# Moving four small steps to other rounds of a merged two-attention turn

## The edit

In the turn's lists: the memory attention's division (`mcore.divide`) goes from round 1 to the end of round 0; the low part of its keys (`keys_low`) from the head of round 2 to the end of round 1; the input quantizer's clip from round 2 to round 1 on VectorE, and its conversion to bfloat16 (`qx.scalar`) from round 2 to round 1 on ScalarE; the memory's layer norm one round later on VectorE and two rounds later on GpSimd. In the opening, the quantizer's first steps for sequence 1 move from turn -2 to just before turn -1, and TensorE's wait for GpSimd's clearing of buffers goes from before turn -2 to after the sum of the weights.

```diff
@@ GpSimd's turn
-                    if g == 1 and live(m - 2):
-                        mln.gpsimd(pool, m - 2)
...
-                    if g == 3 and live(m + 2):
-                        norm_power(m + 2)
-                        mask_row_of(m + 2, p)
+                    if g == 3:
+                        if live(m - 2):
+                            mln.gpsimd(pool, m - 2)
+                        if live(m + 2):
+                            norm_power(m + 2)
+                            mask_row_of(m + 2, p)
@@ ScalarE's turn
+                    if g == 1 and live(s + 2):
+                        qx.scalar(act, s + 2)
                     if g == 2:
-                        if live(s + 2):
-                            qx.scalar(act, s + 2)
@@ VectorE's turn
                     if g == 1:
-                        if live(m - 1):
-                            mcore.divide(dve, m - 1, o)
                         if live(s - 1):
                             output(s - 1)
+                        if live(s + 2):
+                            qx.clip(dve, s + 2)
                     if g == 2:
...
-                        if live(m + 1):
-                            keys_low(m + 1)
...
                     if g == 3:
-                        if live(s + 3):
+                        if live(s + 3) and late(t, -1):
                             quantize_x(s + 3, o)
...
-                    if g == 2 and live(s + 2):
-                        qx.clip(dve, s + 2)
                     if g == 3:
                         if live(m + 2):
                             norm_mean(m + 2)
+                        if live(m - 2):
+                            mln.vector_end(dve, m - 2)
                         if live(m - 1):
                             gate_output(m - 1, o)
                             memory_sum(m - 1)
...
                         if live(s - 1):
                             core.divide(dve, s - 1, o)
+                        if live(m - 1):
+                            mcore.divide(dve, m - 1, o)
                         if live(m + 1):
                             low(nTl[o][:, :], bank[1][:, :], nTh[o][:, :], n_high, m + 1, n_low)
-                    if g == 1 and live(m - 2):
+                    if g == 1 and live(m + 1):
+                        keys_low(m + 1)
+                    if g == 2 and live(m - 2):
                         mln.statistics(dve, m - 2)
-                    if g == 2 and live(m - 2):
-                        mln.vector_end(dve, m - 2)
@@ VectorE's opening
             dve.wait_ge(mask_done, 1)
+            quantize_x(1, 1)
             turn(-1, 1)
@@ TensorE's opening
-            pe.wait_ge(mcore.diag.sem, 6)
             turn(-2, 0)
             pe.wait_ge(wsummed, 5)
             pe.matmul(bank[1][:, 0:4], ones[:, :], wsum[:, :], start=True, stop=True).then_inc(wtotal, 1)
+            pe.wait_ge(mcore.diag.sem, 6)
             turns(turn, pe, -1)
```

## The program it belongs to

```python
def _L1_attn_ref(x, Wq, Wk, Wv, Wo):            # "b": 16 heads of 32
    q, k, v = (bitlinear(x, W) for W in (Wq, Wk, Wv))      # 8-bit rows, ternary weights
    q, k = apply_rope(q, cos, sin), apply_rope(k, cos, sin)
    p = softmax(where(causal, -inf, q @ k.T * scale))
    return bitlinear(p @ v, Wo)
def _L1_xattn_ref(hidden_states, memory_tokens, memory_mask, norm_w, wq, wk, wv, wo, wg):   # "c"
    x = rmsnorm(hidden_states, norm_w)
    attn = softmax(where(mask, (x @ wq.T) @ (memory_tokens @ wk.T).T * scale, -inf))
    return sigmoid(x @ wg.T) * ((attn @ (memory_tokens @ wv.T)) @ wo.T)
x = _layernorm(x + _L1_attn_ref(x, ...))
x = _layernorm(x + _L1_xattn_ref(x, ctx_2048, mask, ...))
```

## The kernel as it stood

| what | value |
|---|---|
| median of three runs | 3149.8 us |
| profiled execution | 3151.56 us, span 3149.8 us |
| TensorE matmul busy, whole span | 2825.4 us, 90% |
| VectorE / ScalarE / GpSimd busy | 61% / 50% / 38% |
| first input transpose of the merged stage | at 1577.2 us |
| last memory-query product of the stage begins | about 2186 us |

### Its profile

One profiled execution on the slowest core, in us unless ns is written; L12 is line 12 of the kernel. 1 busy time (PEld: TensorE's weight loads), 2 busy tenths in 40 slices (PEclk: granted clock), 3 DMA queues, 4 the chain that ended last, 5 costly groups with the idle time before them and its releaser, 6 DMA issues. The chain is left out here.

```text
span 3149.8 us, 50595 instructions
## 1 busy us (share of the span) xinstructions
PE 2825.4 (90%) x17570; PEld 1631.4 (52%) x17570; DVE 1925.0 (61%) x3595; ACT 1587.7 (50%) x3635; POOL 1212.2 (38%) x1234
## 2 busy tenths in 40 slices
PE   6789887999999999699868888888679999999998
PEld 4676763555555555344336555555534444444443
DVE  5788977887787887677467888874532222222224
ACT  7999965655555655554267776664322122212211
POOL 3888967654454553143332111111412222122211
PEclk8999998999999999899969999999789999999999
DMA  4111113000000000300020000000100000000001
GB/s 156 49 45 42 48 40 109 28 8 4 7 7 4 7 4 1 137 24 1 29 89 18 15 14 17 18 15 14 50 14 31 31 31 1 31 32 31 1 1 54
DMA packets 35088, 99.04 MB, mean 31 GB/s; under 512 B 4933, under 2 KB 9413, under 8 KB 31686
## 3 DMA queue, kind: packets, MB, share of 16 engines
q1 hardware_dynamic: 34886, 96.46, 9.1%
HBM read 87.79 MB, written 4.46 MB: 29 GB/s over the span
## 5 line engine op out<-in xcount | busy, mean ns | idle before, releaser
L945 DVE TENSOR_TENSOR m_prod<-m_bank,m_gated 128x512 f32<-128x512 f32 x96 | 66.4, 692 | 506.9 <-ACT m_gated L776 506.9
L720 POOL TENSOR_TENSOR m_aTl<-m_prod,m_aTh 128x512 bf16<-128x512 f32 x96 | 110.9, 1155 | 673.8 <-ACT m_aTh L778 673.8
L1926 POOL TENSOR_TENSOR s_state<-s_state,s_ct 128x512 f32<-128x512 f32 x256 | 326.7, 1303 | 83.5 <-DVE s_state L2101 81.4
L2101 DVE TENSOR_TENSOR_SCAN s_state<-s_decay,s_psd 128x512 f32<-128x512 f32 x256 | 301.9, 1209 | 67.9 <-PE s_psd L2246 34.3
L776 ACT ACTIVATE m_gated<-m_bank 128x512 f32<-128x512 f32 x96 | 57.2, 596 | 549.4 <-PE m_bank L1037 549.4
L1035 PE MATMUL m_bank<-m_xTh,m_wh 128*128 128x512 bf16 x768 | 291.8, 380 | 0.0
L1036 PE MATMUL m_bank<-m_xTl,m_wh 128*128 128x512 bf16 x768 | 291.8, 380 | 0.0
L1037 PE MATMUL m_bank<-m_xTh,m_wl 128*128 128x512 bf16 x768 | 291.8, 380 | 0.0
L2246 PE MATMUL s_psd<-ident,s_v 128*128 128x128 f32 x1024 | 165.0, 286 | 41.8 <-DVE s_state L2101 21.1
L2002 ACT ACTIVATE s_decay<-s_dt,s_nega 128x508 f32<-128x508 f32 x256 | 181.7, 711 | 19.6 <-DVE s_state L2101 19.5
L2015 ACT ACTIVATE s_v<-s_uT,s_bT 128x512 f32<-128x512 f32 x256 | 182.3, 713 | 1.1 <-PE s_psd L2246 1.0
(11 more groups left out here) (512 smaller groups left out, 8097.3 us busy)
## 6 DMA issues: line engine op xcount, KB each, us to landing
m_stage<-in_moe_w_dram SPq DMA_DIRECT2D x8, 2352.0 KB, 9.4
s_ct<-ssm_bc SPq DMA_DIRECT2D x64, 256.0 KB, 3.1
X<-in_x_dram SPq DMA_DIRECT2D x4, 1024.0 KB, 11.7
a_cf<-in_ctxT_dram SPq DMA_DIRECT2D x16, 256.0 KB, 2.6
a_wstage<-in_xa_wq_dram SPq DMA_DIRECT2D x8, 512.0 KB, 3.6
a_wstage<-in_xa_wo_dram SPq DMA_DIRECT2D x8, 512.0 KB, 3.6
f_wstage<-in_ffn_wg_dram SPq DMA_DIRECT2D x4, 1024.0 KB, 6.6
f_wstage<-in_ffn_wu_dram SPq DMA_DIRECT2D x4, 1024.0 KB, 5.8
```

Source lines behind the costliest of these rows:

```text
L1926: pool.tensor_tensor(h, h, ct[t % 4][:, s * P:(s + 1) * P].unsqueeze(1).broadcast_to([P, KB, P]), ALU.mult).then_inc(weighted, 1)
L2101: dve.tensor_tensor_scan(state[i % RING][:, :], decay[t % 2][:, s, :, :].rearrange("p m t -> p (m t)"), ps_d[i % 2][:, :], 0.0, ALU.mult, ...
```

## Measured

The edit saved 1.1% of the run time.

The changed kernel takes 3112.0 us (median of four runs, 3110.1 to 3119.4) against 3146.9 us for the kernel before on the same chips: a ratio of 0.9891, 95% interval 0.9865 to 0.9917, some 35 us faster. Its profiled execution took 3110.12 us with a span of 3108.3 us.

What follows compares the result with a forecast made beforehand. TensorE was taken to set the pace in full turns, with VectorE next near 30 us a turn. From 3149.8 us, 45 us for the waits and 3 us for the opening came off: 3102 us, between 3080 and 3132.

Steps and rivals of the forecast that it cites:

- three waits of TensorE: Merged stage: waits for the division, the keys' low part and the quantizer's conversion, 68.8 us by weight load, should all but vanish.
- What it puts in their place, the memory's norm, feeds only the next sequence and has time.: Merged stage: the memory's norm takes the place of the producers moved forward and is not urgent; no size given.
- I keep three quarters: 45 us over some 15 turns: Merged stage: of about 60 us really lost in the three waits, 45 us come home over some 15 turns.
- about 60 us of waits: Merged stage: what TensorE really loses in the three waits, taken from 68.8 us by the weight load, which runs ahead.
- a turn of 34 us: Full turns of the merged stage: four turns take 136 us, 34 us each, at full clock.
- A turn cannot fall much under 30 us before VectorE makes TensorE wait elsewhere: Full turns: VectorE, busy 28 us a turn plus small gaps between dependent steps, limits a turn to about 30 us.
- The opening, 3 us, from an earlier weights' sum: Opening: freed of waiting for GpSimd's clearing, the weights' sum comes up to 4 us earlier; 3 us counted.
- The way to the other side: Rounds 0 and 3: VectorE delays maxima and gated output, TensorE loses 5 us a turn, about 3162 us; slower: chance 0.04.
- the earlier division delays the low part of the normed input: Merged stage: the earlier division stands ahead of this step, for which the memory output's transpose also waits; no size given.

## Review

### Why the prediction was right, and where its sum was off

The prediction was 3102 us with 3080 to 3132; the time is 3112 us. The direction and the reason, three waits of TensorE that the moves take away, were right; the gain was 35 us where 48 were forecast.

**The main cause of the gain** is that three waits of TensorE in each turn of the merged stage went away. Before, TensorE waited 1.27 us a turn for the memory attention's division, 1.23 for the low part of the keys, and 1.56 for the quantized input, of 36.03 us with 31.46 busy. After the change all three are gone from the full turns, and a turn takes 34.25 us: 4.06 us of waits went, 2.29 us came at other places (1.89 for the low part of the memory's values, 0.24 for that of the probabilities, 0.16 for that of the normed input), and 1.78 us came home.

**What each step was worth alone**, on the kernel before: the norm's move took 1.22 us off a turn and 0.6% off the whole (3128.6 us), the division 1.14 us and 0.4% (3134.3 us), the quantizer 0.7 us and 0.4% (3135.9 us), the opening 0.15% (3143.1 us). The keys' move alone made the kernel 0.2% slower (3150.8 us), since TensorE's clock fell in six turns.

**"What it puts in their place, the memory's norm, feeds only the next sequence and has time."** With this the norm was taken for a step without a part in the gain, and the wait for the keys was credited to the keys' own move. That the wait goes was right, but either move takes it away: with the norm alone moved it was gone, with the keys alone moved it was gone too, and with the keys put back into round 2 of the changed kernel it stayed away and the turn grew by 0.15 us only. VectorE works its list in order: the norm's three statistics steps, from 1850.10 to 1851.31 us in one turn of the kernel before, stood ahead of the keys, and taking them out of round 1 brought the keys forward by about as much as TensorE had waited. Nor did the norm cost nothing in its new place: it delays the memory's values, as the next paragraph shows.

**"I keep three quarters: 45 us over some 15 turns", of about 60 us of waits.** This term was too large, and it is the step that was mis-sized: beside the 4.7 us of the opening alone, some 30 us of the measured 35 are left for it. The 60 us were an estimate from the weight load; by the matmul's own rows the three waits of the kernel before add up to 52.1 us (19.6, 16.3 and 16.2). The term also rested on a turn of 34 us, which is not a turn of the kernel before: 136 us was divided by four without looking for a turn's ends, and a turn took 36.03 us. The changed kernel with all its moves saves 1.78 us a turn, less than the sum of the norm, the division and the quantizer alone, 3.1 us. Part of what was gained at the three places was waited for at a fourth: the product of the memory's output in round 3 now waits 1.89 us a turn for the low part of the memory's values, which VectorE computes from the PSUM bank that the product writes. Two shown causes of that wait are in the change itself. The moved norm is one: its statistics now stand ahead of the values, and with it put back into the changed kernel the wait is 0.4 us and the turn 33.73 us. GpSimd is the other: in the new order its 1.15 us subtraction for the next context starts 0.02 us before a VectorE step on four columns that stands ahead of the values, and that step takes 1.16 us. With the subtraction later it took 0.17 us and the turn fell by 1.0 us to 33.24. The two overlap: with the norm in its old rounds the values are done before that clash can hold them up, and the step held up is the one after them (1.32 us where it takes 0.54 alone; in the kernel before it was this step too, 1.33 us). With the norm put back, c_v the values' low part, c_cTl the context's, X the self attention's layer norm:

```profile
1841.28 0.74 DVE L3006 SCALAR_TENSOR_TENSOR c_v<-b_bank,c_mv,c_v 128x512 bf16<-128x512 f32 x1
1841.82 1.16 POOL L2729 TENSOR_TENSOR c_cTl<-c_cf,c_cTh 128x512 bf16<-128x512 f32 x1 [2.99 <-ACT c_cTh L2797]
1841.94 1.32 DVE L173 TENSOR_SCALAR X<-b_ln_r,b_ln_mv,b_ln_rstd 128x512 f32 x1
```

The Trainium skill, "SBUF — State Buffer", section "Who interferes with whom", says that VectorE and GpSimd share a pair of SBUF ports, that the one that starts first keeps it for its whole instruction, and that a tensor_scalar can be in a mode that needs it. The trace agrees: GpSimd ran from 1876.83 to 1877.98 us, VectorE's tensor_scalar from 1876.85 to 1878.01. The ports themselves no run here shows.

**"A turn cannot fall much under 30 us before VectorE makes TensorE wait elsewhere", since VectorE is busy 28 us of it.** In a full turn of the kernel before it is busy 29.82 us. In the changed kernel VectorE made TensorE wait at 34.25 us already, not because its list is full (29.7 us busy) but because of the order in it. With the values put first in round 3, the same work takes 32.60 us a turn and the whole 3100.9 us (ratio to the kernel before 0.9858, 0.9835 to 0.9880); with the context's subtraction moved too, 32.58 us and 3096.2 us (0.9837, 0.9810 to 0.9864). With both, TensorE is idle 1.45 us of a turn. By the whole time only the kernel with both edits stands clear of the change (0.9891, 0.9865 to 0.9917), and barely; what tells them apart is the turn.

**The opening, 3 us, from an earlier weights' sum.** The size fits: alone the opening's two changes measured 4.7 us (1.6 to 7.9). The reason is not shown. In that run the weights' sum came 0.7 us earlier after TensorE's last work, in the changed kernel 1.4 us (1.9 us counted from the start of each profile), and most of the lead arose between the first two divisions of the self attention, where the granted clock was 0.90 in place of 0.78. So the term may have come out by luck.

**The way to the other side**, that fuller rounds cost TensorE 5 us a turn, did not happen. VectorE did come late in round 3, but with the low part of the memory's values and not with the maxima or the gated output, and it cost 1.89 us. That ahead of the transpose of the memory's output the earlier division delays the low part of the normed input was right and small: 0.16 us a turn.

What stays open is how the gain outside the loop divides. In the profiles the stage gained another 9.6 us in its last turns (97.1 to 87.5 us from the last division of the self attention to the last of the memory attention); with the norm alone that stretch shrank by 6.7 us, with the division alone by 3.9, but no run undid them there only.

### What to carry to other kernels

Where engines work fixed lists in order, ask of each wait what stands ahead of the late step in the releaser's list: moving unrelated work out of its way (the norm) did what moving the step itself (the keys) was meant to do. Find a turn's length from two starts of the same instruction before costing a wait per turn, and treat the sum of the waits as an upper bound (here 4.06 us a turn went and 1.78 came home): the next step in the list becomes the wait. After such a move, look at which instruction of another engine a step now falls beside; here a GpSimd step that started 0.02 us ahead of it cost 1.0 us a turn.

### What the runs showed of the hardware that was not expected

A shorter wait can cost clock. With the low part of the keys moved alone, TensorE's wait in round 2 went and that in round 3 grew from 1.56 to 1.99 us; right after that gap the granted clock was 0.57 in one three-microsecond stretch and 0.86 in the next (between its levels of 1.2 and 2.4 GHz), in a turn that has 1.00 throughout before, and the 128x512 matmuls went from 0.38 to 0.63 us. That cost 1.57 us in each of six turns, 37.32 against 35.75 us in a turn of the same profile that kept its clock. With the quantizer's move added the gap was gone, the clock stayed at 1.00, and the turn was 34.87 us, 2.45 us shorter. A gap of that size does not always do it: the turn of 35.75 us had one of 1.97 us at the same place, and the changed kernel idles 1.89 us in round 3 of each loop turn, where one turn (35.92 us, clock 0.95) lost clock and the five after it kept 1.00. What decides it stays open.

GpSimd can hold up a VectorE step of four columns by 1 us: 1.16 us beside a 128x512 subtraction, 0.17 us without.
